# One transformer-like layer on one core: products without a use in TensorE's waits, a third of the position sums moved from Pool to VectorE, and Pool's constants behind its last gather

## The chip, the cores and the metric

The kernel runs on one core of one Trainium2 chip. The metric is the device time of one execution in microseconds (us), the median of several runs. The engines are TensorE (PE in the profile; PEld is its weight load), VectorE (DVE), ScalarE (ACT), GpSimd (POOL) and SyncE (SP), each with its own instruction stream; they wait for each other on semaphores.

## The reference

2,048 tokens (8 sequences of 256) go through an embedding, a diagonal linear recurrence and a mixture of experts:

```
h = W.T[x] + b + positions                          # 2048 x 128
u = layernorm(h)
Bu = u @ B_bar.T                                    # complex, 64 states
xs = scan over the sequence of  s = Lambda_bar * s + Bu
h = h + gelu(2 * real(xs @ C.T) + D * u)
x = layernorm(h)
logits = x @ router_w.T + router_b                  # 8 experts, top 2, softmax over the two
h = h + sum over the two of weight_k * (silu(x @ fc1a) * (x @ fc1b)) @ fc2 (with biases)
```

The scan is computed by rotation: the input of each position is turned by its angle, a real scan with the decay runs over it, and the result is turned back. The sines and cosines for it are computed in the kernel.

## The kernel before, in words

There are 16 tiles of 128 tokens in four groups (g = 0 to 3) of four tiles. Each engine has its program written out by hand; the order in it is the order of execution, and semaphores (`s_...`) join the programs.

**Start.** VectorE computes the angles' fractions (`frac`, `sfrac`, `cfrac`; `s_frac` counts the last two), ScalarE the sines from them. Pool makes a counting table (`ktab`), the identity, and then issues sixteen indirect gathers of embedding rows (`gather(g)`, four each), eight before and eight behind six constants: `ones_b` (128x128 bf16 ones), `iota_e`, `seen`, `one_row`, `before`, `upto`. Behind the gathers come more constants, and the additions of the position table to groups 2 and 3 (`s_emb`); VectorE does the additions of groups 0 and 1 (`embed_and_radius`, `embed`), each followed by four `bn_stats`. VectorE takes the statistics of groups 2 and 3 in `embedded_sums`.

**Recurrence, for each group.** ScalarE normalizes (`un`), TensorE transposes (`turn_u`), ScalarE copies (`uT`), TensorE multiplies by B (`b_times_u`, two 128x512 f32 products, lines 996 and 997) and by D (`skipped`); VectorE multiplies by cosines and sines, scans, turns back (`scan(g)`, `zrot`); TensorE multiplies by C (`rotated`, line 1013); ScalarE applies gelu; VectorE adds it and takes statistics (`add_gelu`), then computes scale and shift (`norm`). `norm("x0", "u2", "u3")` does it for three groups at once, with 12 aggregations (line 452).

**Router, for each group.** ScalarE normalizes (`rows`), TensorE transposes (`turn_x`, `turn_last_x` for group 3) and computes the logits (`logits`: line 1043 for the bias, 1046 for 8-column products); VectorE picks two experts (`choose`); TensorE computes each token's place among the expert's rows (`positions`, lines 1058 to 1065); VectorE takes the slot (`find_slots`); Pool scatters the rows to `sorted_rows` in HBM, eight indirect transfers a group. TensorE's `count_rows`, `find_ends`, `list_tiles` and VectorE's `early_*` and `late_*` turn the counts into a list of tiles, in three parts.

**Experts.** 39 tiles of 128 sorted rows: SP loads the tile, TensorE transposes it (`turn`, line 1144), VectorE copies the expert's weights (`expert_weights`), TensorE multiplies for gate and linear half (`first`, lines 1154 and 1164), ScalarE applies silu, VectorE combines (`gated`), TensorE multiplies again (`second`, line 1178), ScalarE scales (`keep`), Pool scatters the result to `results`. Between tiles 0 and 4 the router of group 3 and the rest of the tile list are done. At the end the results are read back, summed in pairs and added.

TensorE's program runs in this order: `turn_u(0)`, transposes of B, `b_times_u(0)`, `turn_u(1)`, `skipped(0)`, `rotated(0)`, `b_times_u(1)`, `skipped(1)`, `turn_x(0)`, `logits(0)`, `rotated(1)`, `positions(0)`, and so on for the other groups, then `turn(0)`, `turn(1)`, `first(0)` and the loop over tiles.

## Time and profile before

| | us |
|---|---|
| median of 3 runs | 166.41 (164.71 to 166.73) |
| profiled execution | 165.41 |
| its span, first to last instruction | 163.7 |
| TensorE busy | 114.2 (70%) |
| VectorE busy | 115.1 (70%) |
| ScalarE busy | 73.5 (45%) |
| Pool busy | 95.3 (58%) |
| mean granted TensorE clock | 0.858 |

All times in rows count from the first instruction. "Idle before" is how long the engine stood before an instruction, and the releaser is what ended the wait. In a timeline row the duration of several merged records is from the start of the first to the end of the last, and a product's end holds its way through the array, so that the distance between starts tells more than the duration.

### The profile page before, as it was taken

To read this page: it belongs to the slowest core of one execution; us is meant where nothing else is said; L and a number is where in the kernel's file an instruction comes from. 1 tells how busy PE (TensorE), PEld (TensorE's weight loads), DVE (VectorE), ACT (ScalarE), POOL (GpSimd) and SP (SyncE) were. 2 spreads that over 40 slices of the span, in tenths; PEclk is the share of its full clock that TensorE was granted. 3 is DMA by queue.
4 is the path that set the end of the run, shared out by engine and by line. 5 is a ranking of instruction groups with operands and counts; after the bars stand their busy time and mean duration, and the time that the engine had idled before them with its cause. 6 is when DMAs were issued, how large, how long until landed. Compare 5 with 4: busy or idle time off the path is not lost.

```text
span 163.7 us, 3439 instructions
## 1 busy us (share of the span) xinstructions
PE 114.2 (70%) x764; PEld 96.8 (59%) x764; DVE 115.1 (70%) x479; ACT 73.5 (45%) x236; POOL 95.3 (58%) x114
## 2 busy tenths in 40 slices
PE   0001877439879858668999899999999999990000
PEld 0000446219648538556997799897798999980000
DVE  1899674899599989686275777677677888750183
ACT  3032851045554150166054557765565787770000
POOL 4778779200177777277327777777754667665000
PEclk9999999985899975555559999999999999999555
DMA  4311122980062450145134114334422001110794
GB/s 120 102 48 34 48 63 71 173 289 1 4 210 69 119 190 33 51 104 125 37 89 103 52 53 109 108 98 114 101 75 56 29 32 48 50 47 0 268 362 139
DMA packets 15077, 15.65 MB, mean 96 GB/s; under 512 B 2979, under 2 KB 11685, under 8 KB 15058
## 3 DMA queue, kind: packets, MB, share of 16 engines
q1 hardware_dynamic: 10210, 8.25, 20.4%
q0 software_dynamic: 2784, 5.28, 10.1%
...
q8 instruction: 7, 0.11, 0.3%
...
## 4 chain that ended last, share of the span: by engine, by line
PE 26%; issue 9%; POOL 7%; DVE 6%; DMA 3%; DVEq 1%; POOLq 0%; ACT 0%; ACTq 0%
POOL results L365 7%; PE bank L1178 7%; PE bank L1164 6%; PE bank L1154 6%; PE bank L1196 3%; DMA yres<-results 2%; PE bank L1144 2%; DVE ysum L820 2%; DVE res L823 2%; DMA results<-ysb,dest 1%; PE bank L1046 1%; PE bank L1023 1%; DVE act_h L725 1%; DVEq L711 1%; POOLq L77 0%
## 5 line engine op out<-in xcount | busy, mean ns | idle before, releaser
L354 POOL DMA_INDIRECT sorted_rows<-rows,slot x32 | 33.3, 1039 | 27.0 <-DVE slot L627 18.2
L714 DVE COPY w1b<-w_sb 128x516 f32 x39 | 20.0, 512 | 12.1 <-DVE act_h L725 4.9
L365 POOL DMA_INDIRECT results<-ysb,dest x22 | 21.6, 983 | 11.3 <-issue 8.7
L725 DVE SCALAR_TENSOR_TENSOR act_h<-bank,w1b,sil 128x128 f32<-128x128 f32 x78 | 23.5, 341 | 4.9 <-PE bank L1164 1.8
L1164 PE MATMUL bank<-xT,w1b 128*128 128x128 f32 x156 | 25.9, 292 | 0.6 <-DVE act_h L725 0.6
L1178 PE MATMUL bank<-w_sb,act_h 128*128 x156 | 25.6, 288 | 0.8 <-issue 0.4
L1154 PE MATMUL bank<-xT,w1b 128*128 128x128 f32 x156 | 25.6, 290 | 0.0
L926 ACT ACTIVATE sil<-bank,w1b 128x128 f32<-128x128 f32 x78 | 24.4, 364 | 0.6 <-PE bank L1154 0.6
L917 ACT COPY xT<-bank 128x128 f32<-128x128 f32 x39 | 10.4, 266 | 29.6 <-PE bank L1144 29.6
L365 POOL DMA_INDIRECT results<-ysb,xt x17 | 17.7, 1040 | 9.8 <-ACT ysb L946 7.6
L1164 PEld LDWEIGHTS bank<-xT,w1b 128*128 128x128 f32 x156 | 22.3, 206 | 1.0 <-DVE act_h L725 1.0
L1154 PEld LDWEIGHTS bank<-xT,w1b 128*128 128x128 f32 x156 | 22.6, 208 | 0.0
L1178 PEld LDWEIGHTS bank<-w_sb,act_h 128*128 128x128 f32 x156 | 21.6, 200 | 1.6 <-issue 1.5
L293 POOL DMA_INDIRECT res<-emb_table,tok_sb x16 | 16.8, 1050 | 5.8 <-issue 4.4
L946 ACT ACTIVATE ysb<-bank,gate_w 128x128 f32<-128x128 f32 x39 | 14.5, 373 | 1.1 <-PE bank L1178 1.1
L987 PE MATMUL bank<-ident,un 128*128 128x128 f32 x16 | 3.4, 324 | 16.0 <-ACT un L848 16.0
L1013 PE MATMUL bank<-cmat,zrot 128*128 128x128 f32 x64 | 11.4, 350 | 2.9 <-DVE zrot L587 2.9
L1144 PE MATMUL bank<-ident,xt 128*128 128x128 f32 x39 | 11.9, 304 | 1.0 <-DMA xt<-sorted_rows 0.6
L870 ACT ACTIVATE rows<-res,nmr,rstd 128x128 f32<-128x128 f32 x16 | 6.6, 483 | 13.3 <-DVE nmr L466 13.3
L987 PEld LDWEIGHTS bank<-ident,un 128*128 128x128 f32 x16 | 2.2, 157 | 17.4 <-issue 16.9
L1013 PEld LDWEIGHTS bank<-cmat,zrot 128*128 128x128 f32 x64 | 10.6, 258 | 3.2 <-DVE zrot L587 3.2
L1032 PE MATMUL bank<-ident,rows 128*128 128x128 f32 x12 | 4.4, 412 | 8.4 <-ACT rows L870 8.2
...
## 6 DMA issues: line engine op xcount, KB each, us to landing
...
sorted_rows<-rows,slot POOLq DMA_INDIRECT x32, 2.7
...
```

Of the source, the lines that this page charges most:

```text
L293: gp.indirect_dma_start(res[:, t, :], None, emb_table, bass.IndirectOffsetOnAxis(ap=tok_sb[:, t:t + 1], axis=0)).then_inc(s_gath[g], 16)
L354: gp.indirect_dma_start(sorted_rows[:, :], bass.IndirectOffsetOnAxis(ap=slot[:, k, t:t + 1], axis=0), rows[:, k, t, :], None).then_inc(s_s ...
L365: gp.indirect_dma_start(results[:, :], bass.IndirectOffsetOnAxis(ap=target, axis=0), ysb[i][:, :], None, bounds_check=bound, oob_is_err=Fa ...
L714: v.tensor_copy(w1b[i % 4][:, :], w_sb[:, bass.ds(at, W1)]).then_inc(s_wb, 1)
L725: v.scalar_tensor_tensor(act_h[i % 2][:, q], ps_l[sides(i)][:, q], w1b[i % 4][:, 2 * HID + 2 + c:2 * HID + 3 + c], sil[i % 2][:, q], ALU.a ...
L926: a.activation(sil[i % 2][:, q], ps_g[i % 2][:, q], ACT.Silu, bias=w1b[i % 4][:, 2 * HID + c:2 * HID + c + 1]).then_inc(s_sil, 1)
L946: a.activation(ysb[i][:, :], ps_o[sides(i)][:, 0:D], ACT.Identity, scale=gate_w[:, i:i + 1]).then_inc(s_oe, 1)
L1013: ins = te.matmul(tile_y(j), zrot[:, c, j * P:(j + 1) * P], cmat[:, c, :], start=False, stop=(c == 1 and j % 2 == 1))
L1144: te.transpose(ps_t[:, 0:P], xt[:, i, 0:D], ident[:, :]).then_inc(s_tp, 1)
L1154: ins = te.matmul(ps_g[i % 2][:, c * P:(c + 1) * P], w1b[i % 4][:, c * P:(c + 1) * P], xT[i % 2][:, :], start=True, stop=True)
L1164: ins = te.matmul(ps_l[sides(i)][:, c * P:(c + 1) * P], w1b[i % 4][:, (2 + c) * P:(3 + c) * P], xT[i % 2][:, :], start=True, stop=True)
L1178: ins = te.matmul(ps_o[sides(i)][:, 0:D], act_h[i % 2][:, c * P:(c + 1) * P], w_sb[:, bass.ds(at + W1 + c * D, D)], start=(c == 0), stop=( ...
```

## The change

It adds a helper `idle_products(n, dst)`: n products of `ones_b` with itself, repeated to 512 columns, into a PSUM bank whose content nobody reads. It is called in TensorE's program with 15, 1, 4, 12, 3, 1, 3, 1, 1 and 2 products, 43 in all. `ones_b` is now written ahead of the gathers and has a semaphore of its own. Pool issues all sixteen gathers in a row, and the other five constants stand behind them. The position sums of group 2 (the third group) and their statistics are made by VectorE in `embed(2)`, behind `scan(0)`; the statistics of group 3, whose sums stay on Pool, stand behind `add_gelu(0)`.

```diff
--- before.py
+++ after.py
@@ -48,6 +48,7 @@
 NPRM = 8 + NH + 3 * GT * NR
 AHEAD = 3
 NORMS = ["u0", "u1", "x0", "u2", "u3", "x1", "x2", "x3"]
+EMBED_AT = {1: 0, 2: GT}
 NORM_DONE = {"u0": 2, "u1": 4, "x0": 6, "u2": 6, "u3": 6, "x1": 8, "x2": 10, "x3": 12}
 FULL = [g * GT * K - (NE - 1) for g in (2, 3)]
 SPAN = [(0, FULL[0]), (FULL[0], FULL[1]), (FULL[1], NTILES)]
@@ -209,7 +210,7 @@
 
         s_tok = sem("s_tok"); s_prm = sem("s_prm"); s_pos_in = sem("s_pos_in"); s_bc = sem("s_bc")
         s_rw = sem("s_rw"); s_b2 = sem("s_b2"); s_w = sem("s_w");
-        s_ktab = sem("s_ktab"); s_rooth = sem("s_rooth"); s_ident = sem("s_ident"); s_pool = sem("s_pool"); s_const = sem("s_const")
+        s_ktab = sem("s_ktab"); s_rooth = sem("s_rooth"); s_ident = sem("s_ident"); s_pool = sem("s_pool"); s_ones = sem("s_ones"); s_const = sem("s_const")
         s_dve = sem("s_dve"); s_act = sem("s_act")
         s_gath = [sem(f"s_gath{g}") for g in range(NG)]
         s_frac = sem("s_frac"); s_trig = sem("s_trig"); s_radius = sem("s_radius"); s_decay = sem("s_decay")
@@ -301,22 +302,22 @@
             pool.wait_ge(s_pool, 1)
             gp.affine_select(out=ident[:, :], in_=ident[:, :], compare_op=ALU.not_equal, fill=1.0, base=0,
                              pattern=[[-1, P]], channel_multiplier=1).then_inc(s_ident, 1)
+            gp.memset(ones_b[:, :], 1.0).then_inc(s_ones, 1)
             pool.wait_ge(s_tok, 16)
             gather(0)
             gather(1)
-            gp.memset(ones_b[:, :], 1.0).then_inc(s_pool, 1)
+            gather(2)
+            gather(3)
             gp.iota(iota_e[:, :, :], [[0, GT], [1, NE]], base=0, channel_multiplier=0,
                     allow_small_or_imprecise_dtypes=True).then_inc(s_pool, 1)
             gp.iota(seen[:, 0, :], [[REGION // P, NE]], base=1, channel_multiplier=0,
                     allow_small_or_imprecise_dtypes=True).then_inc(s_pool, 1)
             gp.memset(one_row[:, :], 1.0).then_inc(s_pool, 1)
-            pool.wait_ge(s_pool, 5)
+            pool.wait_ge(s_ones, 1)
             gp.affine_select(out=before[:, :], in_=ones_b[:, :], compare_op=ALU.is_gt, fill=0.0, base=0,
                              pattern=[[1, P]], channel_multiplier=-1).then_inc(s_pool, 1)
             gp.affine_select(out=upto[:, :], in_=ones_b[:, :], compare_op=ALU.is_ge, fill=0.0, base=0,
                              pattern=[[1, P]], channel_multiplier=-1).then_inc(s_pool, 1)
-            gather(2)
-            gather(3)
             gp.iota(iota_t[:, :], [[1, LONGEST]], base=0, channel_multiplier=0,
                     allow_small_or_imprecise_dtypes=True).then_inc(s_pool, 1)
             gp.iota(region_e[:, :], [[0, 1]], base=P, channel_multiplier=REGION,
@@ -330,17 +331,16 @@
             gp.iota(iota_p[:, :], [[0, 1]], base=0, channel_multiplier=1,
                     allow_small_or_imprecise_dtypes=True).then_inc(s_pool, 1)
             gp.memset(pad[:, :], 0.0).then_inc(s_pool, 1)
-            pool.wait_ge(s_pool, 14)
+            pool.wait_ge(s_pool, 13)
             for k in range(K):
                 gp.iota(rows[:, k, :, D:D + 1].bitcast(I32).rearrange("p (g j) o -> p g (j o)", j=GT),
                         [[GW, NG], [1, GT]], base=k * TOKENS, channel_multiplier=GT).then_inc(s_const, 1)
             gp.memset(pad[:, D:D + 1].bitcast(I32), SKIP).then_inc(s_const, 1)
             pool.wait_ge(s_const, 3)
             pool.wait_ge(s_posb, 1)
-            for g in (2, 3):
-                pool.wait_ge(s_gath[g], 16 * GT)
-                e = res[:, GT * g:GT * g + GT, :]
-                gp.tensor_tensor(e, e, pos_sb[:, :, :], ALU.add).then_inc(s_emb, 1)
+            pool.wait_ge(s_gath[3], 16 * GT)
+            last = res[:, 3 * GT:NT, :]
+            gp.tensor_tensor(last, last, pos_sb[:, :, :], ALU.add).then_inc(s_emb, 1)
             bound = pool.alloc_register("last_result")
             pool.reg_mov(bound, K * TOKENS - 1)
 
@@ -470,13 +470,14 @@
                 e = res[:, GT * g:GT * g + GT, :]
                 step(v.tensor_tensor(e, e, pos_sb[:, :, :], ALU.add))
                 for j in range(GT):
-                    begin(v.bn_stats(stats[:, j, :], res[:, GT * g + j, :]))
-                settle()
-
-            def embedded_sums(g):
-                dve.wait_ge(s_emb, g - 1)
+                    begin(v.bn_stats(stats[:, EMBED_AT[g] + j, :], res[:, GT * g + j, :]))
+                settle()
+
+            def last_sums():
+                dve.wait_ge(s_emb, 1)
                 for j in range(GT):
-                    begin(v.bn_stats(stats[:, GT * (g - 1) + j, :], res[:, GT * g + j, :]))
+                    begin(v.bn_stats(stats[:, 2 * GT + j, :], res[:, 3 * GT + j, :]))
+                settle()
 
             def embed_and_radius():
                 dve.wait_ge(s_gath[0], 16 * GT)
@@ -757,9 +758,9 @@
             embed(1)
             norm("u1")
             scan(0)
-            embedded_sums(2)
-            embedded_sums(3)
+            embed(2)
             add_gelu(0)
+            last_sums()
             norm("x0", "u2", "u3")
             scan(1)
             choose(0)
@@ -1015,6 +1016,11 @@
                     if c == 1 and j % 2 == 1:
                         ins.then_inc(s_y, 1)
 
+            def idle_products(n, dst):
+                for _ in range(n):
+                    te.matmul(dst[:, :], ones_b[:, :], ones_b[:, None, :].to_broadcast([P, GT, P]),
+                              start=True, stop=True)
+
             def turn_last_x():
                 g = NG - 1
                 pe.wait_ge(s_xnT, 2 * g)
@@ -1066,18 +1072,24 @@
                                     start=False, stop=(k == K - 1))
                 ins.then_inc(s_pos, 1)
 
+            pe.wait_ge(s_ones, 1)
+            pe.wait_ge(s_frac, 1)
+            idle_products(15, ps_xT[1])
             pe.wait_ge(s_ident, 1)
             turn_u(0)
             pe.wait_ge(s_bbar, 2)
             te.transpose(ps_bT[:, 0:P], bbar[:, 0, :], ident[:, :])
             te.transpose(ps_bT[:, P:2 * P], bbar[:, 1, :], ident[:, :]).then_inc(s_bbarTp, 1)
+            idle_products(1, ps_xT[1])
             b_times_u(0)
             turn_u(1)
             skipped(0)
+            idle_products(4, ps_xT[1])
             rotated(0, 0)
             rotated(0, 1)
             b_times_u(1)
             skipped(1)
+            idle_products(12, ps_xT[1])
             turn_x(0)
             logits(0)
             rotated(1, 0)
@@ -1126,14 +1138,20 @@
             b_times_u(3)
             find_ends(0)
             skipped(3)
+            pe.wait_ge(s_xnT, 4)
+            idle_products(3, ps_xT[1])
             turn_x(2)
             logits(2)
             list_tiles(0)
+            pe.wait_ge(s_rotin, NG)
+            idle_products(1, ps_vs)
             rotated(3, 0)
             rotated(3, 1)
             positions(2)
             count_rows(1)
+            idle_products(3, ps_vs)
             find_ends(1)
+            idle_products(1, ps_vs)
 
             def turn(i):
                 pe.wait_ge(s_xt[i], 16)
@@ -1199,11 +1217,14 @@
             pe.wait_ge(s_table, 2)
             pe.wait_ge(s_w, 16 * NE)
             turn(0)
+            idle_products(1, ps_vs)
             turn(1)
             first(0)
             for i in range(NTILES):
                 if i + 2 < NTILES:
                     turn(i + 2)
+                if i == 0:
+                    idle_products(2, ps_vs)
                 if i == 0:
                     turn_last_x()
                 if i + 1 < NTILES:
```

TensorE's program from its start to the logits of group 0, in the kernel before (`bank` is any PSUM bank; the names in brackets are the semaphores waited for):

```order
L987 MATMUL bank<-ident,un 128x128 [waits s_un,s_ident]
L987 MATMUL bank<-ident,un 128x128 [waits s_un] x3
L1072 MATMUL bank<-ident,bbar 128x128 [waits s_bbar]
L1073 MATMUL bank<-ident,bbar 128x128
L996 MATMUL bank<-uT,bbarT 128x512 [waits s_bbarT,s_uT]
L997 MATMUL bank<-uT,bbarT 128x512
```

The same place in the changed kernel:

```order
L1021 MATMUL bank<-ones_b 128x512 [waits s_frac,s_ones]
L1021 MATMUL bank<-ones_b 128x512 x14
L988 MATMUL bank<-ident,un 128x128 [waits s_un,s_ident]
L988 MATMUL bank<-ident,un 128x128 [waits s_un] x3
L1081 MATMUL bank<-ident,bbar 128x128 [waits s_bbar]
L1082 MATMUL bank<-ident,bbar 128x128
L1021 MATMUL bank<-ones_b 128x512
L997 MATMUL bank<-uT,bbarT 128x512 [waits s_bbarT,s_uT]
L998 MATMUL bank<-uT,bbarT 128x512
```

Fifteen products now stand ahead of the first transpose and one ahead of the first B-times-u product; the rest keeps its order.

VectorE's program behind the first scan (`zrot`), in the kernel before:

```order
L588 TENSOR_TENSOR zrot<-zst,sinw 128x512
L479 BN_STATS stats<-res 128x6 [waits s_emb]
L479 BN_STATS stats<-res 128x6 x3
L479 BN_STATS stats<-res 128x6 [waits s_emb]
L479 BN_STATS stats<-res 128x6 x3
L595 TENSOR_TENSOR res<-res,gel 128x256 [waits s_gel]
L597 BN_STATS stats<-res 128x6 [waits s_dve]
```

The same place in the changed kernel:

```order
L589 TENSOR_TENSOR zrot<-zst,sinw 128x512
L471 TENSOR_TENSOR res<-res,pos_sb 128x512 [waits s_gath2]
L473 BN_STATS stats<-res 128x6 [waits s_dve]
L473 BN_STATS stats<-res 128x6 x3
L596 TENSOR_TENSOR res<-res,gel 128x256 [waits s_gel,s_dve]
L598 BN_STATS stats<-res 128x6 [waits s_dve]
L598 BN_STATS stats<-res 128x6
L596 TENSOR_TENSOR res<-res,gel 128x256 [waits s_gel]
L598 BN_STATS stats<-res 128x6 [waits s_dve]
L598 BN_STATS stats<-res 128x6
L479 BN_STATS stats<-res 128x6 [waits s_emb,s_dve]
L479 BN_STATS stats<-res 128x6 x3
```

The addition of group 2 waits for its gather and no longer for Pool; the one wait for Pool's addition that is left stands behind both additions of the gelu.

TensorE's program ahead of the expert tiles, in the kernel before:

```order
L1101 MATMUL bank<-ones_b,seen 8x1 [waits s_seen]
L1106 MATMUL bank<-tiles_a,before 8x1 [waits s_tiles]
L1107 MATMUL bank<-tiles_a,upto 8x1
L1144 MATMUL bank<-ident,xt 128x128 [waits s_xt0,s_xnT,s_w,s_table]
L1144 MATMUL bank<-ident,xt 128x128 [waits s_te,s_xt1]
L1154 MATMUL bank<-xT,w1b 128x128 [waits s_rotin,s_te,s_wb]
```

The same place in the changed kernel:

```order
L1113 MATMUL bank<-ones_b,seen 8x1 [waits s_seen]
L1021 MATMUL bank<-ones_b 128x512 x3
L1118 MATMUL bank<-tiles_a,before 8x1 [waits s_tiles]
L1119 MATMUL bank<-tiles_a,upto 8x1
L1021 MATMUL bank<-ones_b 128x512
L1162 MATMUL bank<-ident,xt 128x128 [waits s_xt0,s_xnT,s_w,s_table]
L1021 MATMUL bank<-ones_b 128x512
L1162 MATMUL bank<-ident,xt 128x128 [waits s_te,s_xt1]
L1172 MATMUL bank<-xT,w1b 128x128 [waits s_rotin,s_te,s_wb]
```

Three products stand ahead of `find_ends(1)`, one behind it, and one between the transposes of tiles 0 and 1; two more follow the transpose of tile 2.

## Rows read from the trace of the kernel before

**Rows 1.** Page, part 2: busy tenths and granted clock in 40 slices of 4.09 us.
```profile
PE   0001877439879858668999899999999999990000
DVE  1899674899599989686275777677677888750183
PEclk9999999985899975555559999999999999999555
```

**Rows 2.** Chain of waits, 74 us on: start us, us, what.
```profile
...
75.85 0.87 PE bank L1154 x4
...
79.46 1.80 PE bank L1046 x8
```

**Rows 3.** Stretches: start:end, length, busy (x) of PE, PEld, DVE, ACT, POOL; clock, DMA, GB/s.
```profile
30.40:35.30 4.90, 0.00 (x0) 0.00 (x0) 4.56 (x29) 0.51 (x2) 0.00 (x0) 1.00 0.97 224
35.50:42.20 6.70, 6.70 (x28) 5.78 (x28) 5.43 (x22) 3.69 (x11) 0.00 (x0) 0.50 0.13 53
42.40:57.00 14.60, 12.35 (x86) 8.63 (x84) 13.08 (x61) 6.79 (x17) 9.98 (x10) 1.00 0.36 105
...
75.50:86.60 11.10, 11.10 (x61) 10.43 (x62) 5.78 (x40) 4.04 (x13) 5.00 (x6) 0.50 0.30 74
...
91.30:147.50 56.20, 55.53 (x452) 51.32 (x452) 40.64 (x125) 37.26 (x143) 39.70 (x40) 1.00 0.25 69
```

**Rows 4.** Timeline, VectorE: start us, us, what, [idle before <-releaser].
```profile
8.74 0.30 DVE L438 TENSOR_SCALAR sfrac<-frac 128x257 f32<-128x257 f32 x1
...
20.62 0.69 DVE L576 TENSOR_TENSOR rot<-bank,cosw 128x512 f32<-128x512 f32 x1 [1.30 <-PE bank L996]
22.13 0.69 DVE L578 TENSOR_TENSOR rot<-bank,sinw 128x512 f32<-128x512 f32 x1 [0.82 <-PE bank L997]
...
25.52 0.68 DVE L588 TENSOR_TENSOR zrot<-zst,sinw 128x512 f32<-128x512 f32 x1
28.27 0.87 DVE L479 BATCH_NORM_STATS2 stats<-res 128x6 f32<-128x128 f32 x4 [2.07 <-POOL res L343]
...
32.09 0.90 DVE L452 BATCH_NORM_AGGREGATE mv<-stats 128x2 f32<-128x6 f32 x12
...
42.92 0.23 DVE L622 TENSOR_TENSOR ptmp<-bank,pick 128x64 f32<-128x64 f32 x1 [1.67 <-PE bank L1065]
...
81.30 0.39 DVE L604 MAX8 top<-bank 128x8 f32<-128x8 f32 x4 [2.89 <-PE bank L1046]
```

**Rows 5.** Timeline, TensorE, first products and group 0.
```profile
18.54 2.05 PE L996 MATMUL bank<-uT,bbarT 128*128 128x512 f32 x2 [0.61 <-ACT bbarT L893]
20.38 1.71 PE L997 MATMUL bank<-uT,bbarT 128*128 128x512 f32 x2
...
25.65 2.05 PE L1013 MATMUL bank<-cmat,zrot 128*128 128x128 f32 x16 [2.23 <-DVE zrot L587]
27.54 1.02 PE L996 MATMUL bank<-uT,bbarT 128*128 128x512 f32 x2
28.40 1.02 PE L997 MATMUL bank<-uT,bbarT 128*128 128x512 f32 x2
```

**Rows 6.** Timeline, TensorE, groups 0 and 1 and the first tile's transpose.
```profile
39.20 3.48 PE L1013 MATMUL bank<-cmat,zrot 128*128 128x128 f32 x16
...
42.54 0.29 PE L1062 MATMUL bank<-pick,ones_b 128*128 128x24 bf16 x6
...
50.02 1.06 PE L1046 MATMUL bank<-rw_sb,xnT 128*128 128x8 f32 x8
...
70.13 0.45 PE L1144 MATMUL bank<-ident,xt 128*128 128x128 f32 x1 [0.58 <-DMA xt<-sorted_rows]
```

**Rows 7.** Timeline, Pool: gathers eight and sixteen, and the two additions.
```profile
12.36 0.95 POOL L293 DMA_INDIRECT res<-emb_table,tok_sb  x1 [0.30 <-issue]
...
23.84 1.80 POOL L293 DMA_INDIRECT res<-emb_table,tok_sb  x1 [0.30 <-issue]
...
26.97 2.49 POOL L343 TENSOR_TENSOR res<-res,pos_sb 128x512 f32<-128x512 f32 x2
```

## The prediction

> **What bounds the kernel now.** I read the page first: the slices of busy time and of the granted clock [rows 1]. VectorE is at 7 to 9 tenths for most of the first half, TensorE's clock is low in slices 9 to 11 and 15 to 21. The chain of waits, followed back from the end, runs over TensorE's products as far back as 74 us [rows 2]; ahead of that, nearly every VectorE instruction follows the one before. So the first half is VectorE's and the second TensorE's. The stretches [rows 3] show the block that can't be won: from 91.3 to 147.5 us TensorE is busy 55.53 of 56.20 us at clock 1.00. That is the tile loop at full pace; nothing in the change touches it, and it and the 14 us of scatters, read-back and sums behind it shift as one.
>
> Ahead of 91.3 I look for what VectorE waits for [rows 4]: 1.30 and 0.82 us for the first B-times-u products, 2.07 us for Pool's position sums, 1.67 us for the positions of group 0, and 2.89 us for the logits of group 3. Four of the five, 6.68 us, are waits for TensorE. What else TensorE does slowly is covered: its clock is low in slices 15 and 16 too, where VectorE shows 8 and 9 tenths [rows 1].
>
> **TensorE's clock, as rows show it.** The second u product starts 1.84 us after the first at 18.54, but 0.86 us after it at 27.54 [rows 5]. The granted clock reads 1.00 for both; the durations say that the first pair ran at the lower of the two levels (1.2 GHz against 2.4). The clock fell after 4.9 us without a product [rows 3]. It rose near 42.2, behind 3.0 us of gapless products from 39.20 [rows 6], and again near the end of the stretch 75.5 to 86.6, gapless with full-width products in its second half.
>
> **The change, part by part.**
>
> *15 products ahead of the first transposes.* They are released by the clipped fractions at about 9.0 us (8.74 + 0.30, [rows 4]); the ones are written before the token wait, so they are ready. What does a bf16 128x512 product cost? No row has it. The nearest is the same shape in f32, 0.86 us at full clock, in two records [rows 5]: that is the upper end. The lower end is a quarter of it, 0.21 us: half for one record where f32 has two, and half for half the bytes; at half clock both double, to 0.43 and 1.72. The nearest bf16 rows are the 24-column products with the same ones, six of them in 0.29 us at 42.54 [rows 6]: small bf16 products pass in hundredths of a us, where an f32 record of 8 columns takes 0.13 (1.06 by 8). So I take the lower end. The Trainium skill ("TensorE: Matmul & The Clock Gate", section "Wait — 56ns, not 53.3ns?") measures 426.7 ns cold and 215.7 ns warm for 512 bf16 columns; by its figures the sum is the same, and no row of the kernel before shows them. All 15 at half clock are 6.4 us, to 15.4 us; the first transpose starts at 15.95, when the first normed row arrives. So they fit, and they are more gapless work than stood ahead of the rise at 42.2. I take the clock as full by 15.9.
> Then: the transposes stay paced by ScalarE (0.41 us a row), the copies end about 0.2 earlier, the u products run from 18.3 to 20.0 instead of 18.5 to 22.1. VectorE, free at 19.33, multiplies at 19.35 and 20.05 instead of 20.62 and 22.13: **2.05 us** earlier, and zrot ends at 24.15 instead of 26.20.
>
> *The third group's sums on VectorE, last_sums behind the gelu.* VectorE gains an addition of 0.7 us (128x512, as the zrot product of 0.68 in [rows 4]) and one settle; with the four statistics of 0.87 it is 1.6 us, 24.15 to 25.75. By then the first gelu half is there (25.25 + 0.41: rotated products follow zrot as before), and add_gelu takes 1.8 us, to 27.55. Its gather is long landed: Pool's gathers now run on from 13.31 and the twelfth is issued by 18.4 (four more of 1.26 us).
> *Pool.* Six constants (13.31 to 14.51) go behind the last gather; the waits for them close up, so the gathers end at 24.58 instead of 25.64, the constants run to 26.87, and one addition of 1.24 (half of the 2.49) ends at 28.1 [rows 7]. SP's pad write waits on the same constants and starts where it did; SP's weights, queued behind it and behind the last gather, too. VectorE waits 0.55 us for that addition, takes 0.87 of statistics and starts the aggregation at 29.05 instead of 32.09: **3.0 us**, which contains the 2.05. So it is Pool that is late next: VectorE alone would be at 28.5.
>
> *1, 4 and 12 products.* The 1 stands in the 0.8 us before the u product, the 4 (0.85 us) in the 2.23 us before the rotated products [rows 5]. The 12 are 2.6 us, from about 28.4 to 31.0, in a wait that would last until the first row of x0 at 32.2. With a gap of 1.2 us instead of 4.9 the clock does not fall; scan(1) needs no product. Rotated(1) took 3.48 us at half clock against 2.05 in group 0 [rows 5, 6], and the 1.67 us wait hangs on it [rows 4]. Free of it, the last rotated product is 1.05 us behind the last zrot, the picks come at 1.4 us and the positions at 2.0 us behind it, against 3.6 now: **1.55 us**.
>
> *Pool's scatters* wait for the slots, which end that wait; they move with them, so the first tiles are read 4.6 us earlier too.
>
> *3, 1, 3, 1, 1 and 2 products from group 3 on.* Each stands in a wait. But over 2 us without a product are left ahead of find_ends(1) (they end at 69.3, and VectorE's counts set that), and the clock may well fall there, near 70; it costs nothing there, since VectorE waits for nothing. From turn(0) at 70.13 [rows 6] the products fill the holes of some 0.4 and 0.8 us: at half clock TensorE is then without a gap from 70.1 to beyond 77, longer than ahead of either rise above. So it should be at full clock by 77 at the latest, where now it waits until 86.6. From 75.5 to 86.6 it was busy all 11.10 us at 0.50 [rows 3]. What VectorE awaits there is logits(3): first(1), list_tiles, second(0) and the logits themselves, 5.4 us from 75.85 to 81.26 [rows 2]. At full clock it is half of 1.72 for first(1), 0.15, 0.6, and 1.4 for the logits (1.06 of it the 8-column products, [rows 6]), 3.0 in all: ready at 78.9, VectorE starts at 78.9 instead of 81.30, **2.4 us**. Ends: 1.9 if the rise comes only at 77; 2.9 if the clock never fell and the products cost nothing. Behind 81.30 VectorE runs without a wait on TensorE until tile 5, so this is kept.
>
> **Sum.** 3.0 + 1.55 + 2.4 = 6.95 us. The profiled execution took 165.41 us (span 163.7), 1.0 under the median of 166.41; I take the sum from its own time: 165.41 − 6.95 = **158.5 us**, 4.8% under the median. No added term hangs on the tail: Pool's result scatters, 1.29 us each when queued, trail the tiles by the same distance, since slot(3) moves too.
>
> **Rivals.** Each is worked out from the terms above.
> (a) *The clock stays low in the expert loop*: transposes and the 8-column logits do not lift it, so it rises near 86 as now. For: from 59.4 to 86.6 TensorE was busy most of the time and did not rise. Against: gapless full-width work was missing there. Gain 4.55, 160.9 us. The Trainium skill ("TensorE: Matmul & The Clock Gate", Part 4) says that a transpose does not count as busy time the way a product does; by that rule turn_last_x's 1.6 us are lost for the rise, and this rival gets likelier. 16%.
> (b) *The clock falls again around x0's rows*, 31.0 to 35.6, where only four transposes and the logits run: 1.55 lost, 160.0 us. Against it: in group 1 the same mix between 46.9 and 51.3 held 1.00 (the stretch 42.4 to 57.0, [rows 3]). 8%.
> (c) *The change does not do what it says at the start*: the products count for nothing with the clock, here or later. What is left is the moved sums: zrot ends at 26.20, the third group's sums at 27.8, add_gelu at 29.6, last_sums at 30.5: 1.6 us instead of 3.0, and no later term, 163.8 us. Against: no row shows why bf16 products should count less than f32 ones. 9%.
> (d) *Slower: the products last longer than the holes.* At the upper end, 0.86 us each at full clock and 1.72 at half, the first 15 last some 15 us even if the clock rises after 5, to 24.3 instead of 15.95. Less the faster u products, zrot is 6.3 us late, and with Pool's wait covered the aggregation 4.7; the 12 then last 10.3 us where the hole has under 4, which makes the positions of group 0 over 9 us late; the expert loop gives 2.4 back: about 172 us. At 0.43 us each it is still 3.7 us faster by the same steps, 161.7. So it decides from about 0.6 us a product at full clock. 4%.
>
> **Numbers.** Forecast 63%, its own range 157.3 to 159.8 (the 1.9 to 2.9 above, and half a us for gap sizes); (a) 16%, (b) 8%, (c) 9%, (d) 4%. The range of 8 in 10, with (a) and (b) in it, is 156.8 to 162.0. A measurement tells about 2% from no change, so faster means under 163.1: forecast, (a), (b), 0.86 with a little of (c); same 0.11; slower 0.03.
>
> **What would show it.** Start: u products 0.86 us apart; zrot(0) ending near 24.1; a short VectorE wait for Pool's addition; aggregation of 12 near 29.1. Middle: no clock of 0.50 between 31 and 38, the wait of 1.67 gone. Late (4.6 us earlier): clock full before 73, the wait for logits(3) under 1 us. Wrong if the first transpose starts after 16.2 us, or the tile loop's last 56 us change length.

## The result, and the profile after

The changed kernel took 161.64 us in the median of 10 runs (160.96 to 165.43), the kernel before, on the same chip, 165.86 us (164.04 to 167.13). The ratio is 0.978 with a 95% interval of 0.973 to 0.983: the change is faster, by 1.7 to 2.7%; whether by more than 2% stays open. The forecast was 158.5 us and a gain of 6.95 us; the medians are 4.2 us apart. The time lies in the range of 8 in 10 (156.8 to 162.0), but above the forecast's own range of 157.3 to 159.8. These ratios leave out executions more than 1.5% above the fastest of their kernel; the profiled execution of the changed kernel is such a one (163.79 us, span 162.1; called the first profile here), as are those of e3, e5 and e11, so a second profile of the changed kernel (e1 below, 160.87 us, span 159.1) is read beside it.

The page's slices of the first profile answer to [rows 1] (4.05 us a slice, busy tenths, and the granted clock):

```profile
PE   0075897969889949865897899999999999990000
DVE  1899779997797799685667676787668788740283
PEclk9999879995795985799869999999999999998555
```

The same slices of e1 (3.98 us each):

```profile
PEclk9999999995999995599689999999999999997555
```

Before, the clock was low in two blocks, slices 9 to 11 and 15 to 21. Now it is low in several short ones, and not in the same places in two executions of the same program.

VectorE's timeline in the first profile (start, us, what, [idle before <-releaser]; answers to [rows 4]):

```profile
20.02 0.69 DVE L577 TENSOR_TENSOR rot<-bank,cosw 128x512 f32<-128x512 f32 x1 [0.78 <-PE bank L997]
21.73 0.69 DVE L579 TENSOR_TENSOR rot<-bank,sinw 128x512 f32<-128x512 f32 x1 [1.02 <-PE bank L998]
...
30.51 0.90 DVE L452 BATCH_NORM_AGGREGATE mv<-stats 128x2 f32<-128x6 f32 x12
...
41.27 0.22 DVE L623 TENSOR_TENSOR ptmp<-bank,pick 128x64 f32<-128x64 f32 x1 [1.73 <-PE bank L1071]
...
79.45 0.39 DVE L605 MAX8 top<-bank 128x8 f32<-128x8 f32 x4 [1.36 <-PE bank L1052]
```

The same view of e1, with the additions of the gelu (L596) in it:

```profile
19.37 0.69 DVE L577 TENSOR_TENSOR rot<-bank,cosw 128x512 f32<-128x512 f32 x1 [0.19 <-PE bank L997]
20.23 0.69 DVE L579 TENSOR_TENSOR rot<-bank,sinw 128x512 f32<-128x512 f32 x1 [0.17 <-PE bank L998]
...
26.04 0.42 DVE L596 TENSOR_TENSOR res<-res,gel 128x256 f32<-128x256 f32 x1
26.50 0.49 DVE L598 BATCH_NORM_STATS2 stats<-res 128x6 f32<-128x128 f32 x2
26.90 1.19 DVE L596 TENSOR_TENSOR res<-res,gel 128x256 f32<-128x256 f32 x1
...
29.56 0.90 DVE L452 BATCH_NORM_AGGREGATE mv<-stats 128x2 f32<-128x6 f32 x12
...
40.12 0.23 DVE L623 TENSOR_TENSOR ptmp<-bank,pick 128x64 f32<-128x64 f32 x1 [1.55 <-PE bank L1071]
...
76.62 0.39 DVE L605 MAX8 top<-bank 128x8 f32<-128x8 f32 x4 [1.36 <-PE bank L1052]
```

Against [rows 4], the aggregation starts 2.53 us earlier in e1 (32.09 to 29.56), the positions of group 0 (L623) 2.80 (42.92 to 40.12), the choice of group 3 (L605) 4.68 (81.30 to 76.62), the span is 4.6 shorter. So the three terms of the sum came out as 2.53, 0.27 and 1.88 where 3.0, 1.55 and 2.4 were forecast. The first profile reached only 1.58 at the aggregation: its clock was low at the first u products.

TensorE's timeline in e1 (answers to [rows 5, 6]) shows the products, the holes and what ran at which level:

```profile
9.08 4.95 PE L1021 MATMUL bank<-ones_b 128*128 128x512 bf16 x15 [9.08 <-DVE sfrac L438]
15.81 1.39 PE L988 MATMUL bank<-ident,un 128*128 128x128 f32 x4 [1.77 <-ACT un L849]
...
18.24 1.10 PE L997 MATMUL bank<-uT,bbarT 128*128 128x512 f32 x2 [0.61 <-ACT bbarT L894]
...
28.26 2.75 PE L1021 MATMUL bank<-ones_b 128*128 128x512 bf16 x12
32.80 1.49 PE L1038 MATMUL bank<-ident,rows 128*128 128x128 f32 x4 [1.79 <-ACT rows L871]
...
36.25 3.62 PE L1014 MATMUL bank<-cmat,zrot 128*128 128x128 f32 x16 [0.64 <-DVE zrot L588]
...
72.46 0.67 PE L1172 MATMUL bank<-xT,w1b 128*128 128x128 f32 x4
...
74.56 0.71 PE L1196 MATMUL bank<-w_sb,act_h 128*128 x4 [0.81 <-issue]
...
75.53 1.06 PE L1052 MATMUL bank<-rw_sb,xnT 128*128 128x8 f32 x8
```

The twelve products took 2.75 us with the last one's way through the array, about 0.21 each. `rotated(1)` took 3.62 us, as slow as before (3.48, [rows 6]), because the clock had fallen by its start (0.66 from 36.0 to 36.5 us, 0.50 up to 37.5). The tile loop did not change: a stretch of 56.20 us holds this much of TensorE's work (e1, columns as in [rows 3], where it was 55.53):

```profile
86.60:142.80 56.20, 55.49 (x451) 51.18 (x452) 40.77 (x126) 37.38 (x144) 38.29 (x39) 1.00 0.25 70
```

### The profile page after: what moved, and what is told of

The parts are those of the page before. It is cut to its first block, busy times and chain, and to the rows that moved or that the text cites. A ratio compares the mean times of both kernels' runs of the same rounds, so it can differ in the third digit from the quotient of the medians.

```text
span 162.1 us, 3528 instructions
## 1 busy us (share of the span) xinstructions
PE 122.0 (75%) x807; PEld 97.7 (60%) x807; DVE 115.8 (71%) x480; ACT 73.3 (45%) x236; POOL 92.6 (57%) x113
## 4 chain that ended last, share of the span: by engine, by line
PE 20%; issue 11%; POOL 7%; DVE 7%; DMA 5%; DVEq 2%; ACT 1%; ACTq 1%; POOLq 0%
POOL results L365 7%; PE bank L1196 5%; PE bank L1182 5%; PE bank L1172 4%; DMA yres<-results 4%; PE bank L1214 3%; DVE act_h L726 2%; PE bank L1162 1%; DVEq L712 1%; DMA results<-ysb,dest 1%; DVE ysum L821 1%; DVE res L824 1%; PE bank L1052 1%; ACTq L974 1%; ACT rows L871 0%
## 5 line engine op out<-in xcount | busy, mean ns | idle before, releaser
L1182 PE MATMUL bank<-xT,w1b 128*128 128x128 f32 x156 | 24.6, 281 | 1.0 <-DVE act_h L726 1.0
L1172 PE MATMUL bank<-xT,w1b 128*128 128x128 f32 x156 | 24.4, 280 | 0.0
L1196 PEld LDWEIGHTS bank<-w_sb,act_h 128*128 128x128 f32 x156 | 20.9, 195 | 2.7 <-issue 2.7
L1182 PEld LDWEIGHTS bank<-xT,w1b 128*128 128x128 f32 x156 | 20.9, 195 | 1.4 <-DVE act_h L726 1.4
L1172 PEld LDWEIGHTS bank<-xT,w1b 128*128 128x128 f32 x156 | 21.3, 197 | 0.1
L365 POOL DMA_INDIRECT results<-ysb,xt x17 | 16.9, 997 | 7.4 <-ACT ysb L947 4.0
L1021 PE MATMUL bank<-ones_b 128*128 128x512 bf16 x43 | 12.4, 421 | 9.1 <-DVE sfrac L438 9.1
L294 POOL DMA_INDIRECT res<-emb_table,tok_sb x16 | 15.7, 981 | 5.7 <-issue 4.6
L1014 PE MATMUL bank<-cmat,zrot 128*128 128x128 f32 x64 | 12.7, 379 | 1.3 <-DVE zrot L588 1.3
L1014 PEld LDWEIGHTS bank<-cmat,zrot 128*128 128x128 f32 x64 | 11.8, 286 | 2.4 <-DVE zrot L588 2.3
L1021 PEld LDWEIGHTS bank<-ones_b 128*128 128x128 bf16 x43 | 4.4, 106 | 13.5 <-issue 10.9
L864 ACT ACTIVATE gel<-bank 128x256 f32<-128x256 f32 x8 | 3.1, 383 | 14.2 <-PE bank L1014 14.1
```

The lines of the kernel that those rows point to most:

```text
L294: gp.indirect_dma_start(res[:, t, :], None, emb_table, bass.IndirectOffsetOnAxis(ap=tok_sb[:, t:t + 1], axis=0)).then_inc(s_gath[g], 16)
L365: gp.indirect_dma_start(results[:, :], bass.IndirectOffsetOnAxis(ap=target, axis=0), ysb[i][:, :], None, bounds_check=bound, oob_is_err=Fa ...
L1014: ins = te.matmul(tile_y(j), zrot[:, c, j * P:(j + 1) * P], cmat[:, c, :], start=False, stop=(c == 1 and j % 2 == 1))
L1021: te.matmul(dst[:, :], ones_b[:, :], ones_b[:, None, :].to_broadcast([P, GT, P]), start=True, stop=True)
L1172: ins = te.matmul(ps_g[i % 2][:, c * P:(c + 1) * P], w1b[i % 4][:, c * P:(c + 1) * P], xT[i % 2][:, :], start=True, stop=True)
L1182: ins = te.matmul(ps_l[sides(i)][:, c * P:(c + 1) * P], w1b[i % 4][:, (2 + c) * P:(3 + c) * P], xT[i % 2][:, :], start=True, stop=True)
```

## The experiments

The theory after the result: the idle products work on the clock at the price forecast, but the clock still falls in holes that they leave or where TensorE does little but transposes, and not at the same places in every execution. Rivals: the moves of the sums and constants cost what the products bring (Pool and VectorE in each other's way), or the late products do nothing.

All ratios are to the kernel before on the same chip (medians 165.1 to 165.5 us), with their 95% interval. The medians in the table are of all executions of a kernel.

| | edit | median us (lowest to highest, runs) | ratio |
|---|---|---|---|
| e1 | none | 161.45 (160.87 to 165.49, 6) | 0.977 (0.972 to 0.982) |
| e2 | moves alone | 165.8 (164.51 to 166.48, 12) | 1.001 (0.998 to 1.005) |
| e3 | products alone | 163.11 (161.38 to 166.11, 6) | 0.981 (0.976 to 0.987) |
| e4 | first four calls | 165.01 (162.47 to 165.84, 12) | 0.988 (0.983 to 0.993) |
| e5 | x0's holes filled | 159.97 (159.33 to 164.36, 7) | 0.971 (0.964 to 0.977) |
| e6 | all holes from there on | 160.08 (159.26 to 161.0, 6) | 0.969 (0.963 to 0.975) |
| e7 | and from the ones on | 159.34 (159.07 to 160.52, 6) | 0.967 (0.961 to 0.973) |
| e8 | e1, all sums on VectorE | 163.16 (162.1 to 163.93, 4) | 0.990 (0.982 to 0.997) |
| e9 | e7 without the moves | 160.59 (159.96 to 161.03, 4) | 0.975 (0.968 to 0.983) |
| e10 | e7, all sums on VectorE | 159.66 (159.18 to 161.31, 5) | 0.968 (0.961 to 0.975) |
| e11 | e1, products from the ones on | 163.41 (161.02 to 164.87, 10) | 0.980 (0.974 to 0.985) |
| e12 | e7, last hole at the start closed | 159.32 (159.23 to 159.83, 5) | 0.965 (0.960 to 0.970) |

### e1: the changed kernel again

> The changed kernel as it is, for a profile of another execution. The one seen so far shows the granted clock at 0.50 in 18.7 to 22, 35.7 to 42.6, 49.4 to 52.8 and 59.7 to 66.5 us, and at 1.00 from there to 80. Theory 1 (transposes and 8-column logits do not hold the clock, and the products stand ahead of them, not among them): 161.5 us, about 4.3 under the kernel before, and the clock is at 0.50 again for one or two stretches between 31 and 53 us, at other places in time. Theory 2 (that one execution was an unlucky one, and the middle is normally at full clock): 161.5 us too, but no stretch at 0.50 between 31 and 57 us, and the wait of VectorE for the positions of group 0 under 0.3 us.

It gave the second profile read above. The gap to the forecast is there in this execution too: of the 6.95 us, 4.68 came. Its clock read 0.50 from 36.5 us to about 39, from 60 to 66 and again at 78 us, so the first theory held; that the holes are the cause is for the edits below to show.

### e2 and e3: each half alone

e2 is the changed kernel without its products, e3 the products with sums and constants placed as before:

```diff
# e2: all ten calls out
-            idle_products(15, ps_xT[1])
...
# e3
-            embed(2)
+            embedded_sums(2)
+            embedded_sums(3)
             add_gelu(0)
-            last_sums()
...
-            gp.tensor_tensor(last, last, pos_sb[:, :, :], ALU.add).then_inc(s_emb, 1)
+            for g in (2, 3):
+                pool.wait_ge(s_gath[g], 16 * GT)
+                e = res[:, GT * g:GT * g + GT, :]
+                gp.tensor_tensor(e, e, pos_sb[:, :, :], ALU.add).then_inc(s_emb, 1)
```

> The changed kernel without any of its 43 idle products: only VectorE's sums for the third group and Pool's order are left. If these two moves are worth what the rows of the kernel before gave without a faster TensorE, 1.6 us less than before: 164.3 us. If the rival holds that the moved addition and the constants beside VectorE's work eat it up (in the changed kernel Pool's two masks took 0.72 and 0.82 us where they had taken 0.29), 165.5 us or the same as before. The wait for Pool's sums (2.07 us before) should be gone in either case.

> The kernel before with all 43 idle products, and the ones written ahead of the gathers; sums and Pool's constants as before. Theory 1: the products bring 2.5 to 3 us, in the expert loop (the wait for the logits of group 3, 2.89 us before, falls to about 1.4) and little at the start, since Pool's sums then hold VectorE up at the old time: 163 us. If products and moves add up without a rest, this and the run without products give the 4.2 us of the whole change together; if the start needs both (Pool's wait covers what TensorE wins), they give less than the whole.

The moves alone bring nothing (1.001), the products alone 1.9%; together the two give less than the whole (2.3% in e1), but by no more than the intervals allow, so that the start needs both is not shown here. e3's median is the 163 us expected. Its profiled execution (166.11 us) does not show where the gain comes from: there VectorE still waited 2.86 us for the logits of group 3, where about 1.4 were expected, and the clock had fallen again by 78 us. VectorE's timeline of e2 shows what became of the moves in one execution:

```profile
29.39 0.43 DVE L596 TENSOR_TENSOR res<-res,gel 128x256 f32<-128x256 f32 x1 [1.39 <-ACT gel L864]
...
32.12 0.90 DVE L452 BATCH_NORM_AGGREGATE mv<-stats 128x2 f32<-128x6 f32 x12
```

The sums no longer wait for Pool, but in this execution `rotated(0)` ran at half clock from 25.94 on, the gelu came late and VectorE waited 1.39 us for it: a wait took the place of the one removed, and the aggregation stands at 32.12, as before (32.09).

### e4: without the six later calls

```diff
-            idle_products(3, ps_xT[1])
...
-            idle_products(3, ps_vs)
             find_ends(1)
-            idle_products(1, ps_vs)
...
-                if i == 0:
-                    idle_products(2, ps_vs)
```

> The changed kernel with its first four calls alone (15, 1, 4 and 12 products), none from group 3 on. If the later eleven products are what keeps the expert loop's start at full clock, this is 1.9 us slower than the whole change (163.4 us), TensorE is at 0.50 up to about 85 us, and the wait for the logits of group 3 is near 2.9 us. If the clock would rise there anyway, 161.5 us.

VectorE's timeline of e4 at the choice of group 3, and the granted clock by slices (4.05 us):

```profile
79.09 0.39 DVE L605 MAX8 top<-bank 128x8 f32<-128x8 f32 x4 [2.89 <-PE bank L1052]
```

```profile
PEclk9999999965999955555559999999999999999555
```

The wait for the logits is 2.89 us again, to the hundredth that of [rows 4], and the low block from slice 15 on is back; in e1 it is 1.36. So the six late calls (eleven products) were worth 1.5 us at that wait in these two executions. The ratios of e4 and e1, 0.988 and 0.977, are 1.1% or 1.8 us apart with intervals that do not meet, near the 1.9 us expected; the medians differ by 3.6.

The eleven products do not secure that gain, however. The profiled executions of e3, e5 and e11 have them too, and the wait was 2.86, 2.90 and 2.90 us. In e5:

```profile
79.83 0.39 DVE L605 MAX8 top<-bank 128x8 f32<-128x8 f32 x4 [2.90 <-PE bank L1054]
```

In all three the granted clock was back at 1.00 at 72 us and had fallen to 0.50 by 74 us (e5, e11) or 77.5 us (e3). TensorE stood 1.15 or 1.16 us ahead of the transposes of group 3's rows in these three, but also in the first profile, whose clock held and whose wait was 1.36 us. What decides between the two stays open.

### e5, e6, e7: the holes filled

e5 puts products where the clock fell in e1: 18 instead of 12 ahead of x0's rows, one between its transposes, two behind its logits. e6 does the same in the other groups and the first tiles; e7 adds products from the moment the ones are written:

```diff
# e5
-            idle_products(12, ps_xT[1])
-            turn_x(0)
+            idle_products(18, ps_xT[1])
+            turn_x(0, (ps_uT, ps_uT))
# turn_x now calls idle_products(1, ps_uT) ahead of transposes 2 to 4
             logits(0)
+            idle_products(2, ps_uT)
# e6, more of these, as here
-            idle_products(1, ps_vs)
+            idle_products(5, ps_vs)
...
-            idle_products(3, ps_vs)
+            idle_products(8, ps_vs)
# e7
-            pe.wait_ge(s_frac, 1)
-            idle_products(15, ps_xT[1])
+            idle_products(30, ps_xT[1])
+            pe.wait_ge(s_trig, 2)
+            idle_products(6, ps_xT[1])
+            pe.wait_ge(s_radius, 1)
+            idle_products(8, ps_xT[1])
```

> The changed kernel with more products around the rows of x0: 18 instead of 12 ahead of turn_x(0), one between its transposes, two behind the logits of group 0. The last profile of the changed kernel shows the clock at 0.50 for the rotated products of group 1 (3.62 us instead of 2.05) and a wait of 1.55 us for the positions of group 0, behind 5.2 us in which TensorE had only transposes and logits. Theory 1 (such a stretch does not hold the clock, full-width products do): rotated(1) takes 2.05 us, the wait is under 0.3 us, and the median falls by 1.2 to 1.4 us, to 160.2. Rival (the fall has to do with how long the engine stood idle ahead of turn_x(0), 1.8 us, or with nothing in the program): the same median as the changed kernel, 161.5 us, and the wait stays in the profile.

> As e5, and also more products in the holes of groups 1 to 3 and of the first expert tile (4 ahead of turn_x(1), 8 instead of 3 ahead of turn_x(2), 5 instead of 1 ahead of rotated(3), 8 instead of 3 and 2 instead of 1 around find_ends(1), 5 instead of 2 ahead of turn_last_x and one between its transposes, 3 ahead of second(0)). Theory 1: the clock holds through groups 1 to 3 in nearly every execution; VectorE waits for TensorE there only in unlucky ones, so the median gains little on e5 (0.3 us, 159.9), but the spread of the ten executions, 4.5 us in the changed kernel, falls under 2 us. Rival (a product too many stands in the way of real work): slower than e5 by up to 1 us, with VectorE waiting for logits or positions.

> As e6, and the products at the start begin as soon as the ones are written (30 of them near 2 us), go on behind the sines (6) and behind the decay's radius (8), in place of the 15 behind the fractions. In the slower profile of the changed kernel the 15 ended at 13.9 us, the first transpose came at 15.9, and the clock fell at 18.7: VectorE then waited 0.78 and 1.02 us for the first u products, in the faster one 0.19 and 0.17. Theory 1: with the hole closed that does not happen any more; no wait over 0.3 us there, median 159.6 us and no execution over 161.5. Rival: the products at the start only raise the chance, and slow executions stay as frequent as in e6.

TensorE's timeline of e5 around `rotated(1)`:

```profile
34.47 0.38 PE L1021 MATMUL bank<-ones_b 128*128 128x512 bf16 x1
34.69 0.27 PE L1040 MATMUL bank<-ident,rows 128*128 128x128 f32 x1
...
36.14 0.59 PE L1021 MATMUL bank<-ones_b 128*128 128x512 bf16 x2
36.89 2.05 PE L1014 MATMUL bank<-cmat,zrot 128*128 128x128 f32 x16 [0.16 <-DVE zrot L588]
```

`rotated(1)` takes 2.05 us instead of 3.62, and VectorE no longer waits for the positions of group 0. e5's median is 159.97 us, where 160.2 was expected and e1's was 161.45; the intervals of the two ratios still touch, so the wait that is gone is the firmer evidence. The Trainium skill ("TensorE: Matmul & The Clock Gate", Part 4) says that a transpose does not count as busy time the way a product does. The traces agree as far as they go: with only transposes and narrow products from 32.80 to 36.25 the clock fell (e1), with one full-width product between every two transposes it did not (e5, e6, e7). They do not single out the transposes. The same edit shortened the wait ahead of them, from 1.79 us in e1 to 0.50 in e6 and e7 and none in e5, and the one behind the logits from 0.64 to about 0.2. The length of the wait ahead does not decide it alone: it was 0.86 us in e11, 1.26 in the first profile and 1.79 in e4, and the clock fell in each of them between 33.5 and 36 us.

e6's median is 160.08 us, no better than e5's, where 159.9 was expected; its six executions lie within 1.7 us, under the 2 us expected. In its profile the clock still fell once, between 67 and 71 us, and the wait for the logits of group 3 was 1.78 us.

e7 is read from the page and from VectorE's timeline:

```profile
PEclk9999999999999999999999999999999999999555
```

```profile
14.88 0.15 DVE L559 TENSOR_TENSOR nmr<-root_p,root 128x4 f32<-128x4 f32 x1
...
29.45 0.91 DVE L452 BATCH_NORM_AGGREGATE mv<-stats 128x2 f32<-128x6 f32 x12
...
38.45 0.23 DVE L623 TENSOR_TENSOR ptmp<-bank,pick 128x64 f32<-128x64 f32 x1
...
75.01 0.39 DVE L605 MAX8 top<-bank 128x8 f32<-128x8 f32 x4 [1.41 <-PE bank L1056]
```

With the clock full to the end of the tile loop the terms are 2.64, 1.83 and 1.82 us, 6.29 in all, and the span is 6.4 shorter (157.3 to 163.7). That is 0.66 us short of the forecast's sum. e7's profiled execution, the fastest of its six, took 159.07 us and the slowest 160.52, under the 161.5 expected. The intervals of e5, e6 and e7 overlap widely, so what the products at the start add is not told apart from nothing.

### e8 and e10: the last position sums on VectorE too

e8 is the changed kernel, e10 is e7, each with Pool's one addition gone:

```diff
-            pool.wait_ge(s_gath[3], 16 * GT)
-            last = res[:, 3 * GT:NT, :]
-            gp.tensor_tensor(last, last, pos_sb[:, :, :], ALU.add).then_inc(s_emb, 1)
...
-            last_sums()
+            embed(3)
```

> The changed kernel with the position sums of group 3 on VectorE as well, none on Pool. In the profile of the changed kernel the gelu addition that ran beside Pool's addition took 1.19 us instead of 0.42, and the start term came out 2.5 us instead of the 3.0 forecast. If VectorE's 128x256 addition is held up by Pool's 128x512 one, it takes 0.42 us here, the aggregation of 12 starts at 29.5 us as in the changed kernel (0.77 won, 0.7 for the addition that it does itself), and the time is the same, 161.5 us. If the 1.19 has another cause, it stays and the kernel is 0.7 us slower.

> The kernel of e7 with the position sums of group 3 on VectorE too (as in e8), so that Pool adds nothing. e8's median was 163.16 us beside 161.45 of the changed kernel, though its aggregation of 12 started at the same 29.54 us. Theory: that difference is where TensorE's clock fell, not the sums; with the clock held full the aggregation starts near 29.5 and the median is 159.2 to 159.6, as in e7. Rival: VectorE's extra addition of 0.7 us costs its own length, or Pool's work later on is disturbed by it: 160 us or more.

VectorE's timeline of e8 at the same place as e1's above:

```profile
26.95 0.41 DVE L593 TENSOR_TENSOR res<-res,gel 128x256 f32<-128x256 f32 x1
27.39 0.49 DVE L595 BATCH_NORM_STATS2 stats<-res 128x6 f32<-128x128 f32 x2
27.91 0.69 DVE L468 TENSOR_TENSOR res<-res,pos_sb 128x512 f32<-128x512 f32 x1
...
29.54 0.90 DVE L449 BATCH_NORM_AGGREGATE mv<-stats 128x2 f32<-128x6 f32 x12
```

And Pool's timeline of e1:

```profile
24.51 0.73 POOL L319 TENSOR_SCALAR_AFFINE_SELECT upto<-ones_b 128x128 bf16<-128x128 bf16 x1
...
26.55 1.26 POOL L343 TENSOR_TENSOR res<-res,pos_sb 128x512 f32<-128x512 f32 x1
```

In e1 the second gelu addition starts at 26.90, while Pool's addition runs (to 27.81), and ends at 28.09: 1.19 us instead of 0.41, 0.28 behind Pool's end. Without Pool's addition it takes 0.41, but VectorE then does 0.69 us of addition itself: 29.54 against 29.56, nothing won. The Trainium skill ("SBUF — State Buffer", section "Who interferes with whom") says that a VectorE instruction with two SBUF inputs and a GpSimd instruction that reads SBUF can't run side by side, the later one waits. The trace agrees to about 0.1 us: 0.41 us more from Pool's end would be 28.22.

e8's median is 1.7 us above e1's, in 4 runs, with the same start; e10's is 159.66 beside e7's 159.34. So with the holes filled the placement of this addition shows no worth either way, as expected of e10. e8's deficit fits where the clock fell, in its one profile: 0.02 us ahead of e1 at the aggregation, it is 0.18 behind at the positions of group 0 (40.30 us) and 1.23 behind at the choice of group 3 (77.85), with the granted clock at 0.57 from 42 to 46 us and 0.50 from 74 to 76, where e1 has 1.00. Why all four executions of e8 are above 162 stays open. In e10's profiled execution, the slowest of its five, the clock fell at the first u products, so that the aggregation started at 30.93 us instead of near 29.5, and once more from 59.5 to 62.5 us, although the holes are filled there too.

### e9: e7 without the moves

The edit is that of e3, made to e7: sums and constants placed as before, all products kept.

> The kernel of e7 (idle products from the ones on, in every hole up to the experts) with the position sums and Pool's constants placed as in the kernel before. Theory: the moves bring something only where the clock is full, for then the gelu of group 0 is early and VectorE's wait for Pool is what stands in the way. In e3 the aggregation of 12 started at 31.26 us in an execution whose first products ran at full clock, in e7 at 29.45: 1.8 us, nothing behind gives it back, so a median of 161.1 us (e7: 159.3). Rival: Pool's and VectorE's additions disturb each other in e7 as much as the wait costs here, so the two are within half a us. Rival: the clock does it all, and this kernel is at 159.3 too.

160.59 us is 1.25 us above e7's median, where 1.8 were expected; the intervals of the two ratios overlap, so the size is read from the traces. VectorE's timeline of e9:

```profile
15.42 0.16 DVE L559 TENSOR_TENSOR nmr<-root_p,root 128x4 f32<-128x4 f32 x1
...
26.89 0.87 DVE L480 BATCH_NORM_STATS2 stats<-res 128x6 f32<-128x128 f32 x4 [2.14 <-POOL res L344]
...
30.70 0.90 DVE L453 BATCH_NORM_AGGREGATE mv<-stats 128x2 f32<-128x6 f32 x12
```

With the clock full the moves take the wait of 2.14 us for Pool away, and the aggregation is 1.25 earlier (30.70 to 29.45), of which 0.9 is left in the span (158.2 to 157.3); at the old clock (e2) they were worth nothing. Of the 1.25, 0.54 are there by 15 us: the scale of u0 (`nmr`) starts at 14.88 in e7 (its first row above) instead of 15.42. Of these, 0.38 arise while Pool's constants run beside VectorE's short instructions in e9, between 13.3 and 14.2 us; 0.16 were there before. That was no term of the forecast.

### e11 and e12: what is left to chance at the start

e11 has e7's start in the changed kernel. The wait ahead of the first transpose shrinks to 0.33 us, but the products end at 11.44 and leave a hole of 2.04 us ahead of the last eight: the hole was moved more than closed. e12 closes it in e7:

```diff
             pe.wait_ge(s_trig, 2)
-            idle_products(6, ps_xT[1])
+            idle_products(13, ps_xT[1])
```

> The changed kernel with products from the ones on (30, 6 and 8 instead of 15), so that the hole of 1.8 to 2.0 us ahead of the first transpose is filled; all later products as in the changed kernel. Theory: the executions of the changed kernel spread from 160.9 to 165.5 us because the clock falls in several holes, of which this is one (it costs the first u products their 1.6 us in an unlucky one); the holes around x0's rows and behind them are left. So the aggregation starts at 29.5 in every profile, rotated(1) still takes about 3.6 us, and the median stays at 160.9 to 161.5 us, with a few slow executions less. Rival: the start alone decides the spread, and the median comes to 160 us or below as in e6 and e7.

> The kernel of e7 with 13 instead of 6 products behind the sines, so that TensorE's hole of 1.5 to 2.2 us ahead of 13.5 us is nearly closed. In the profiles of e10 and e11, whose program up to 22 us is that of e7, the clock fell at 18.6 us and VectorE waited 1.4 to 1.6 us longer for the first u products; in e7 and e9 it did not. Theory: that hole is what leaves the start to chance; closed, no execution loses the 1.5 us: aggregation of 12 at 29.4 to 29.5, median 159.2, and none above 160.3. Rival: the fall at 18.6 comes from the 0.6 us ahead of the first u product and the transposes before it, so it stays, and some executions are at 160.5 to 161.5 as in e10. Rival: 7 more products reach beyond the first normed row and delay the transposes: every execution later by up to 1 us.

TensorE's timeline of e11, and the stretch of its first u products (columns as in [rows 3]):

```profile
13.48 1.90 PE L1021 MATMUL bank<-ones_b 128*128 128x512 bf16 x8 [2.04 <-DVE col L532]
15.71 1.39 PE L988 MATMUL bank<-ident,un 128*128 128x128 f32 x4 [0.33 <-ACT un L849]
...
18.14 1.56 PE L997 MATMUL bank<-uT,bbarT 128*128 128x512 f32 x2 [0.61 <-ACT bbarT L894]
```

```profile
18.60:22.00 3.40, 3.40 (x8) 1.70 (x7) 1.69 (x5) 1.87 (x6) 2.79 (x3) 0.51 0.23 58
```

e7 has the same instructions at the same times, to within 0.1 us, up to 18.14 us (a hole of 1.92 instead of 2.04), and its clock stayed at 1.00 there. e10, with a hole of 2.15, lost it as e11 did.

The profiles of all these kernels sort by this hole, the longest wait among or behind the idle products ahead of the first transpose. The clock was still 1.00 at the u products behind waits of 0.58 us (e8), 1.38 (e4), 1.54 (e9), 1.60 (e6), 1.77 (e1) and 1.92 (e7), and 0.51 to 0.57 behind 1.93 (e5), 2.01 (the first profile), 2.04 (e11), 2.15 (e10) and 2.23 (e3). What differs by chance is then not only what a hole does but how long it is: the same fifteen products took 6.14 us in e8, 5.36 in e4, 4.95 in e1 and 4.72 in the first profile, and the sooner they are done, the longer TensorE stands. The order is of eleven profiles (e2 and e12 have no such hole, and the clock of e12 held); no edit set the length of this hole alone.

e11's median, 163.41 us, is above both expectations, and its aggregation started at 30.17 us, not at 29.5: more products at the start did not bring back the changed kernel's median, let alone e6's. Four of its ten executions took 161.0 to 161.5 us, the others 163.0 to 164.9. What made six of them slow is seen for one only, the profiled one: it lost 1.5 us at the first u products, and its slices show three more low places later.

TensorE's timeline of e12, and the stretch from its first product into the expert loop:

```profile
2.08 13.86 PE L1021 MATMUL bank<-ones_b 128*128 128x512 bf16 x51 [2.08 <-POOL ones_b L305]
15.91 1.39 PE L988 MATMUL bank<-ident,un 128*128 128x128 f32 x4
```

```profile
2.10:74.00 71.90, 65.11 (x363) 37.21 (x363) 62.75 (x302) 30.89 (x74) 44.45 (x56) 1.00 0.39 106
```

The products reach 0.2 us beyond the first normed row, and the clock is full throughout; the aggregation starts 0.2 later than in e7, at 29.65 us. Its five runs lie within 0.6 us, 159.23 to 159.83. That fits the theory; with five runs it does not prove that no execution falls. e12 and e7 are the best versions, 3.3 to 3.5% under the kernel before and 2.3 us under the changed one by their medians.

## Why the prediction was right or wrong

**What bounds the kernel.** Right: the tile loop kept its length, and all that was won lies ahead of it, in VectorE's waits for TensorE and Pool.

**The price of a product**, 0.21 us at full and 0.43 at half clock: right (12 in 2.75 us; 15 in 4.72 and 4.95, between the 3.2 and 6.4 of the two levels). The upper end, and rival (d) with it, fell: the first transpose started at 15.81 and 15.87, before 16.2.

**"I take the clock as full by 15.9."** It was full then, but did not always stay so. The u products were 0.93 us apart in e1 (0.86 was named) and 1.48 in the first profile, which ran them at half clock from 18.7 on. The working took all 15 products at half clock, to 15.4; the clock rose within them, they ended near 14 and left a hole of 1.8 to 2.0 us. Faster products made a longer hole, which the working did not foresee.

**Start, 3.0 us; measured 2.53 in e1, 1.58 in the first profile.** Of the 2.05 from the u products 1.80 came (zrot ended at 24.40 instead of 26.20, forecast 24.15). That Pool is late next was right, but not how: VectorE never waits for its addition, it is slowed beside it, 0.8 us in one gelu addition, where the working had a wait of 0.55. The two differences, 0.25 and 0.23, are the 0.47 that the term fell short. The working had also taken every Pool instruction moved as free for VectorE.

**Middle, 1.55 us; measured 0.27.** This is the step that failed: "With a gap of 1.2 us instead of 4.9 the clock does not fall". It fell, in every profile whose holes around x0 were left (the first, e1, e3, e4, e8, e11), in the rows that rival (b) names or within a us behind them, and the wait of 1.67 stayed at 1.55. In e1 the gaps were 1.8 us ahead of the transposes and 0.6 behind the logits, with nothing but transposes and narrow products between. The argument against (b), that group 1 held 1.00 with the same mix, was of one execution; in the first profile after, the clock is low there too, and so is it in e3's and e5's. With products in these places (e5 to e7) the wait went, and the term came to 1.83 us in e7. Rival (b) had 8% and happened, but its 160.0 us is not the whole: the other two terms fell short as well.

**Late, 2.4 us; measured 1.88, at its lower end but not for its reason.** That end stood for a clock that rises only at 77; in e1 it was full from 67 us to 77, as forecast. The mechanism was right in e1: its wait is 1.36 us, e4's the old 2.89. Rival (a), a clock that stays low to the end of this stretch, did not happen to the changed kernel, but e3, e5 and e11 show that the wait can be 2.9 us with the same products. In e1 the wait should have been under 1 us. From the start of `first(1)` at 72.46 to VectorE at 76.62 it takes 4.16 us at full clock, where the working had 3.0. The difference lies ahead of `second(0)`. From the start of `first(1)` to its start the working had 1.0 us (0.86 and 0.15); e1 took 2.10 (72.46 to 74.56), 0.81 of it standing without a wait for anything that the profile shows. At half clock, in the kernel before, it took no longer, 2.03 us:

```profile
75.64 1.07 PE L1154 MATMUL bank<-xT,w1b 128*128 128x128 f32 x4
...
77.67 1.22 PE L1178 MATMUL bank<-w_sb,act_h 128*128 x4
```

Only about half of that shows in the term, since `first(1)` came 0.6 us sooner than the 75.85 that the working counted from (72.46 and the 2.80 won before it make 75.26). So the full clock gave nothing back ahead of `second(0)`, and this is in e7's 1.41 us too (70.78 to 72.91, 2.13 us). What holds `second(0)` up stays open.

**The sum.** 165.41 − 6.95 was to be 158.5 us. The clock held gives 6.29 (e7), e1's profile of the changed kernel 4.68: of the 2.27 missing, 1.28 are the middle term, 0.52 the late one, 0.47 the start. The median is 0.8 above e1's profiled execution, the fastest of its six; that the clock falls in further places in the others fits the first profile, but was not seen in them. The forecast had treated the clock as a function of the program; with holes left it differs from one execution to the next.

**Rival (c)**, moves without the clock worth 1.6 us, had its own error: e2 gained nothing. In its profile the gelu comes late at half clock, and the wait for it takes the place of the wait for Pool.
